# Order of a cast and a PSUM copy on VectorE, in each step of a graph-attention kernel

### What is the reference?

```python
h = jnp.maximum(_layernorm(x), 0.0)
q, k, v = split_heads(h @ Wq.T + bq), split_heads(h @ Wk.T + bk), split_heads(h @ Wv.T + bv)
scores = jnp.einsum('bhqd,bhkd->bhqk', q, k) / np.sqrt(32)
attn = jax.nn.softmax(jnp.where(adj == 0, -jnp.inf, scores))
x = x + einsum('bhqk,bhkd->bhqd', attn, v) @ Wo.T + bo     # heads merged before Wo
h = jnp.maximum(_layernorm(x), 0.0)
mi, mj = h @ Wi.T, h @ Wj.T                                # Wi, Wj: halves of W
x = x + deg * (mi + b) + einsum('ij,bjo->bio', a, mj)      # a: adj as float, deg: its sums
```

### What was edited?

In each step VectorE casts the last two key tiles of unit s-1 first, and then copies the two turned tiles of unit s-2 from PSUM. Both instructions keep their operands, waits and signals.

```diff
                     for k in r.plan.sums_at(s):
                         inverse_sums(r, k)
+                    for u in r.plan.unit_at(s, 1):
+                        probs_hi(r, u)
                     for u in r.plan.unit_at(s, 2):
                         copy_half(r, u)
-                    for u in r.plan.unit_at(s, 1):
-                        probs_hi(r, u)
                     side(r, s)
```

### What did one profiled run look like?

The page is one execution under the profiler, slowest core; times in us unless marked ns, Lnnn a source line. Parts: engine busy times, 40 slices in busy tenths (PEclk is TensorE's granted clock), DMA queues, the critical chain, the costliest instruction groups (busy, mean ns, idle before and its releaser), DMA issues.

```text
span 1385.6 us, 33847 instructions
## 1 busy us (share of the span) xinstructions
PE 1263.4 (91%) x11846; PEld 861.0 (62%) x11846; DVE 1179.6 (85%) x2836; ACT 1123.6 (81%) x2170; POOL 833.2 (60%) x1200
## 2 busy tenths in 40 slices
PE   3589989899989999999999999899999999899987
PEld 2346655577656775577755776567755777556654
DVE  5489989888889888988898888888899888888873
ACT  4389988888888887888888888888888888788863
POOL 1035656766667656766667666676567666574462
PEclk9889999999999999999999999999999999999998
DMA  6656765656555765567656666556656675652331
GB/s 228 175 123 142 156 134 121 137 134 153 139 129 122 153 148 127 125 136 157 145 127 134 129 152 133 135 119 155 155 126 127 137 158 145 123 123 71 71 78 47
DMA packets 467848, 184.52 MB, mean 133 GB/s; under 512 B 361568, under 2 KB 458208, under 8 KB 467680
## 3 DMA queue, kind: packets, MB, share of 16 engines
q1 hardware_dynamic: 467680, 182.36, 58.1%
HBM read 64.82 MB, written 33.55 MB: 71 GB/s over the span
## 4 chain that ended last, share of the span: by engine, by line
PE 58%; DVE 13%; issue 9%; DMA 7%; ACT 5%; POOL 4%; SPq 3%; DVEq 0%; ACTq 0%; POOLq 0%
PE t_ps L661 15%; PE s_ps L650 11%; PE o_ps L683 9%; PE side_ps L796 7%; DMA h_t<-h 5%; PE side_ps L736 5%; PE side_ps L775 4%; DVE probs L1032 3%; PE side_ps L747 3%; PE o_ps L689 2%; DVE probs L1048 2%; ACT probs L853 2%; DVE probs_t L1039 2%; SPq L553 2%; POOL probs L1210 1%
## 5 line engine op out<-in xcount | busy, mean ns | idle before, releaser
L1032 DVE CUSTOM_DVE_ANT_0 probs<-s_ps,mask_add 128x1024 f32<-128x1024 f32 x504 | 614.6, 1220 | 135.3 <-PE s_ps L650 130.0
L853 ACT ACTIVATE probs<-probs,neg_max 128x1024 f32<-128x1024 f32 x504 | 580.9, 1153 | 142.3 <-DVE neg_max L1032 139.9
L1210 POOL TENSOR_TENSOR probs<-probs 128x256 f16<-128x256 f32 x504 | 348.0, 690 | 393.8 <-DVE probs L1048 393.8
L661 PE MATMUL t_ps<-ident,probs 128*128 128x128 f32 x3024 | 428.6, 276 | 42.1 <-ACT probs_t L859 23.3
L661 PEld LDWEIGHTS t_ps<-ident,probs 128*128 128x128 f32 x3024 | 354.0, 141 | 177.6 <-issue 53.3
L859 ACT COPY probs_t<-t_ps 128x512 f32<-128x512 f32 x512 | 295.0, 576 | 34.0 <-PE t_ps L661 28.3
L650 PE MATMUL s_ps<-k_op,q_op 128*128 128x512 f16 x1024 | 308.8, 384 | 9.7 <-DMA k_op<-qk_next 9.2
L683 PE MATMUL o_ps<-probs_t,v_op 128*32 128x256 f32 x3072 | 208.0, 389 | 7.0 <-DVE o L1061 6.9
L1039 DVE COPY probs_t<-t_ps 128x256 f32<-128x256 f32 x512 | 210.9, 412 | 2.0 <-PE t_ps L661 2.0
L1048 DVE CAST probs<-probs 128x256 f16<-128x256 f32 x504 | 178.5, 354 | 0.2 <-ACT probs L853 0.2
L650 PEld LDWEIGHTS s_ps<-k_op,q_op 128*128 128x128 f16 x1024 | 86.5, 98 | 100.6 <-issue 38.8
(11 more groups left out here) (89 smaller groups left out, 1346.4 us busy)
## 6 DMA issues: line engine op xcount, KB each, us to landing
x_in<-in_x SPq DMA_DIRECT2D x64, 256.0 KB, 3.2
qk_next<-qk SPq DMA_DIRECT2D x32, 256.0 KB, 2.6
probs_t<-probs SPq DMA_TRANSPOSE x512, 2.5
qk_other<-qk SPq DMA_DIRECT2D x32, 256.0 KB, 2.6
out<-base SPq DMA_DIRECT2D x32, 256.0 KB, 2.5
v_next<-m SPq DMA_DIRECT2D x24, 256.0 KB, 2.4
v_op<-v_next SPq DMA_DIRECT2D x16, 384.0 KB, 3.7
probs_t<-in_adj SPq DMA_DIRECT2D x8, 512.0 KB, 12.0
```

The costliest lines, as they stand in the source:

```text
L661: mm = pe.transpose(t_ps[:, half, P * j:P * j + P], probs_of(u)[:, P * k:P * k + P], ident32[:, :])
L853: nc.scalar.activation(at, at, ACT.Exp, bias=neg_max[:, u:u + 1], scale=-1.0, accum_out=row_sum[:, u:u + 1]).then_inc(r.sems["exp"], 1)
L1032: nc.vector.tensor_tensor_reduce(out=probs_of(u), in0=s_ps[:, u % 2, :], in1=mask_add[:, 2 * qb + qt, :], scale=-1.0, scalar=3e38, op0=ALU ...
L1210: nc.gpsimd.tensor_tensor(probs16[:, u % 4, 1, :], probs_of(u)[:, KT * P:N], probs16[:, u % 4, 0, :], ALU.subtract).then_inc(r.sems["plo"], 1)
```

### How long did it take before?

| what | value |
|---|---|
| median of 3 runs | 1388.84 us (1388.7 to 1391.35) |
| the profiled execution | 1387.42 us, span 1385.6 us |
| PE busy | 1263.4 us, 91% |
| DVE busy | 1179.6 us, 85% |
| ACT busy | 1123.6 us, 81% |
| POOL busy | 833.2 us, 60% |
| chain that ended last, by engine | PE 58%, DVE 13%, issue 9%, DMA 7%, ACT 5%, POOL 4% |
| mean granted TensorE clock | 0.985 |

### What was predicted before the run?

The prediction took TensorE and VectorE to bound the steps in turn. VectorE's net growth of 15 to 20 us, a third of it (about 5 us) on the path that sets the end, gave 1394 us, range 1383 to 1405.

### What happened to the run time?

Run time went up by 0.65%.

With the cast first the kernel takes 1400.13 us (median of 6 runs, 1395.05 to 1405.22), against 1389.24 us for the kernel before on the same chip (6 runs, 1388.7 to 1393.03). The ratio is 1.0065, with a 95% interval from 1.0042 to 1.0088: slower by about 9 us by the ratio (the medians lie 10.9 us apart). The profiled execution is the longest of the six, 1405.22 us, with a span of 1403.4 us, while the profiled execution of the kernel before (1387.42 us) was shorter than all six of its runs. So the two profiles lie 17.8 us apart in span, more than the kernels do. The mean granted TensorE clock is 0.985 in both profiles, so the clock does not explain the loss.

A forecast was written before the change was run, and what follows sets the result against it.

The forecast's parts named there:

- The cast stalls for up to 0.33 us more: On VectorE, the cast now first stalls earlier on GpSimd's subtraction: 75 casts estimated at 0.5 us, some 25 us more.
- TensorE, which waited for the copy 28 times, waits 5 to 8 us more: On TensorE, the PSUM copy ends later by one cast, 0.28 us, and 28 waits for it grow by 5 to 8 us.
- The cast of the normalised output gains about 15 us: On VectorE, the low part finishes earlier and frees this cast: 64 times about 0.23 us, 15 us less.
- Other side casts would meet the earlier low part: On VectorE, other side casts that come first would now meet GpSimd's earlier low part; no size was given.
- The sum for VectorE: Net VectorE time over the whole kernel was claimed to grow by 15 to 20 us.
- A third of VectorE's growth lies on the path: Of VectorE's net growth of 15 to 20 us, a third was put on the path that sets the end.
- that 5 us: The growth put on the path that sets the kernel's end: about 5 us, a third of VectorE's net growth.

### Why was the prediction right in its result, and where it was not?

The main cause of the measured loss is the cast's wait for GpSimd ahead of the copy, in 27 of the 64 steps of a batch element. There GpSimd is often still at work for the step before when VectorE's mask ends. The cast waits until GpSimd is through; the copy from PSUM does not need to, but now stands behind it; and TensorE cannot turn the next unit until the copy has emptied its bank. With the cast first in those 27 steps alone the kernel took 1.012 times the time before (1.0085 to 1.0155); with the cast first in the other 37 alone it took 0.9907 times (0.9887 to 0.9928). The whole change gave 1.0065 (1.0042 to 1.0088). In the profiles its steps are 15.5 us longer in those 27 and 1.3 us in the other 37, measured from the start of one mask to the start of the next.

The Trainium skill, page "SBUF — State Buffer", section "Who interferes with whom", has it that VectorE and GpSimd share one pair of ports to SBUF, held by one instruction at a time, that casts in VectorE's two-port modes take it, and that an instruction with at most one SBUF input outside these modes does not. The traces agree: in one step of a batch element the cast took 1.05 us, ending 0.15 us after GpSimd's subtraction, while the copy from PSUM has the same mean, 412 and 413 ns, in both orders.

- *The cast stalls for up to 0.33 us more because the copy no longer hides part of the wait, some 25 us on VectorE.* Right in kind, and somewhat too large: 20.0 us (354 to 394 ns in 504 casts).
- *TensorE, which waited for the copy 28 times, waits 5 to 8 us more.* Too small. The forecast counted only the cast's free length of 0.28 us on the old number of waits. Its matmuls waited 16.4 us more (14.9 to 31.3) and its weight loads 34 us more (24.8 to 58.8), because the copy is late by the cast's stall as well: a whole cast of 1.05 us stood ahead of it in the step just told. The forecast put most of the loss on VectorE's own chain. The runs speak for TensorE's wait instead: that of the weight loads was 58.2 us with the cast first in the 27 steps alone and 85.3 us in the slowest kernel, at 1.0232 times the time before, but 27.6 us, near that of before, where the cast came first in the other 37. No run changed this wait and nothing else, so it is not shown that it carries all of the loss.
- *The cast of the normalised output gains about 15 us.* The direction was right, 8.4 us of it came (508 to 377 ns).
- *Other side casts would meet the earlier low part (the second part that GpSimd derives from the cast).* They did, and this was left without a price: 38 us of VectorE, the operation on two columns that forms the negative mean among them (254 to 414 ns). The sum for VectorE, 15 to 20 us, was thereby too low: busy time rose by 44.4 us. It had also counted TensorE's 5 to 8 us as time of VectorE, and its terms, 25 and 5 to 8 less 15, give 15 to 18. But little of the side operations' growth set the end: with the cast first in the 37 steps alone these operations still stalled (467, 561 and 379 ns), and the kernel was faster than before; with GpSimd's low part held back until the copy had ended, the message and h casts and the negative mean fell to 340, 429 and 247 ns, and the kernel took 1426.88 us, 1.0232 times the time before.
- *A third of VectorE's growth lies on the path.* No share of VectorE's busy time holds from run to run: with GpSimd's low part held back VectorE was busy for 1225.0 us, against 1224.0 us with the change alone, and the ratio was 1.0232 against 1.0065. In the profiled pair it was 17.8 of 44.4 us, but these two executions lie further apart than the medians do. So the direction was forecast from the right stall, and that 5 us came near the 9 of the ratio is in part luck: the growth of VectorE and the wait of TensorE were both put too low, and the share that linked them to the time was a guess.

A second part of the loss is the order by itself. With nearly all of GpSimd's operations cut to 8 columns hardly a cast stalled (means of 286 and 287 ns), and the new order took 1347.94 us against 1342.01. In the full kernel that part cannot be read off alone: with the new order in the 37 steps without stalls the kernel gained 0.9%. What that gain is made of was not tried and stays open; the mean granted TensorE clock was higher in those runs (0.986 to 0.990) than in the runs of the kernel before beside them (0.980 to 0.985), so a part of it may be the clock. The two parts, 0.9907 and 1.012, multiply to about 1.003, below 1.0065; with the intervals of the three this is within the noise, so whether the parts simply add up is not shown.

### What carries over to other kernels?

When two independent instructions of one engine can be swapped, put the one that may be held up by another engine behind the one that another engine is waiting for; the stall then overlaps with useful work. Decide it step by step where the program is unrolled: the same swap cost 1.2% in 27 steps and gained 0.9% in the other 37. And price a stall by who waits behind it, which the waits of the weight loads showed here, more than by the engine's own busy time: VectorE was busy for 1224.0 and 1225.0 us in two kernels whose ratios to the time before were 1.0065 and 1.0232.

### What did the runs show of the hardware?

An operation on two columns was held up as well: the negative mean, with its two inputs in SBUF, went from 254 to 414 ns on average, and took 0.51 us beside GpSimd's subtraction against 0.15 us without. Not only GpSimd's subtractions and additions held up the cast: after the change 43 of the 194 casts that took over 0.32 us began during a copy on GpSimd, and ended about 0.15 us after it like the others. The matmul rows can hide part of a wait that the weight loads show: with short GpSimd operations the two orders differ by 0.4 us in the matmuls' waits for the copy (1.3 and 1.7 us) and by 10.5 us in those of the weight loads (5.6 and 16.1 us), at 5.9 us of time. And starting GpSimd's subtraction later, to keep it off VectorE's side operations, moved the stalls to other instructions: the cast that now comes first grew from 394 to 433 ns, the cast of the output from 377 to 613 ns, and the kernel took 1.0232 times the time before, against 1.0065 with the change alone.
